# Order of the indirect transfers in the last layer's loop of a four-layer graph network: five gathers and then five scatters, in place of gather and scatter in turn

## The diff under test

In each turn of the last layer's main loop the five gathers of the group ahead are issued first; then comes the wait for the group of this turn (`ready`), then its five scatters. Before, a gather and a scatter were issued in turn, with `ready` behind the first gather. The number of transfers, their sizes, and the semaphores waited on are the same.

```diff
                 source_free(ahead)
                 mine, theirs = order(turn.ring(3)[0]), order(ahead.ring(3)[0])
-                for k in range(T):
-                    source(ahead, theirs[k], first)
-                    if k == 0:
-                        ready(turn)
-                    scatter(turn, mine[k])
+                for t in theirs:
+                    source(ahead, t, first)
+                ready(turn)
+                for t in mine:
+                    scatter(turn, t)
                 pool.sem_inc(retired, 1)
```

## What the kernel has to compute

```python
past, future = (edge_index[0], edge_index[1])     # src, dst
fwd_in = concat([x[future], x[past], edge_attr], axis=1)
flow_fwd = mlp(fwd_in, W1f, b1f, W2f, b2f)
fwd_agg = segment_sum(flow_fwd, future, n)        # destinations are sorted
bwd_in = concat([x[past], x[future], edge_attr], axis=1)
flow_bwd = mlp(bwd_in, W1b, b1b, W2b, b2b)
bwd_agg = segment_sum(flow_bwd, past, n)          # sources are in no order
return mlp(concat([fwd_agg, bwd_agg], axis=1), W1n, b1n, W2n, b2n)
```

## Where the time went without the edit

| | |
|---|---|
| median of 3 runs | 21310.87 us (21305.66 to 21319.04) |
| the profiled execution | 21230.33 us; its span in the trace 21228.4 us |
| GpSimd (POOL) busy, whole span | 15277.9 us, 72% |
| TensorE (PE) busy, whole span | 16566.3 us, 78% |
| first and last gather issue of the last layer | at 12855.7 us and 20978.4 us |
| first and last scatter issue of the last layer | at 12880.4 us and 21007.6 us |
| granted TensorE clock, 14000 to 20000 us | 0.52 |
| data moved by DMA, 14000 to 20000 us | 75 GB/s |

### Profiler output for the unedited kernel

One profiled execution on the slowest core, in us unless ns is written; L12 is line 12 of the kernel. 1 busy time (PEld: TensorE's weight loads), 2 busy tenths in 40 slices (PEclk: granted clock), 3 DMA queues, 4 the chain that ended last, 5 costly groups with the idle time before them and its releaser, 6 DMA issues.

```text
span 21228.4 us, 320077 instructions
## 1 busy us (share of the span) xinstructions
PE 16566.3 (78%) x71454; PEld 12804.8 (60%) x71454; DVE 10118.2 (48%) x33501; ACT 5075.3 (24%) x13921; POOL 15277.9 (72%) x15653
## 2 busy tenths in 40 slices
PE   0999999997777777766666667777877778778775
PEld 0677777767777777655555554555555555555553
DVE  0788888883333333466666663333333333333333
ACT  0566666650000000122222221111111111111111
POOL 0677777767777777777777776777777777777774
PEclk9999999995555555566556555555555555555555
DMA  8211111111111111122222223222222222222223
GB/s 73 33 27 27 27 27 27 27 27 17 17 17 17 17 17 17 28 41 41 41 41 41 41 41 80 75 75 75 75 75 75 75 75 74 75 75 74 75 75 113
DMA packets 1787660, 1045.44 MB, mean 49 GB/s; under 512 B 1161951, under 2 KB 1566656, under 8 KB 1787458
## 3 DMA queue, kind: packets, MB, share of 16 engines
q1 hardware_dynamic: 1241538, 593.18, 10.9%
q0 software_dynamic: 520000, 415.40, 10.4%
q10 hardware_dynamic: 26080, 36.41, 2.3%
HBM read 977.30 MB, written 102.47 MB: 51 GB/s over the span
## 4 chain that ended last, share of the span: by engine, by line
PE 37%; POOL 28%; issue 16%; DMA 13%; ACTq 2%; DVEq 1%; DVE 1%; ACT 1%; POOLq 0%; SPq 0%
POOL xs L613 18%; PE ps L732 13%; DMA arena<-flows,idx 7%; POOL flows L647 6%; DMA xs<-rows,idx 5%; PE ps L1004 5%; POOL arena L630 4%; PE ps L874 4%; PE ps L744 4%; PE ps L1002 3%; PE ps L964 3%; PE ps L719 2%; ACTq L1116 2%; PE ps L1025 1%; PE ps L1012 1%
## 5 line engine op out<-in xcount | busy, mean ns | idle before, releaser
L613 POOL DMA_INDIRECT xs<-rows,idx x6250 | 6035.1, 966 | 1935.9 <-issue 1879.0
L613 POOL DMA_INDIRECT xs<-in_x,idx x3125 | 2949.8, 944 | 1736.7 <-issue 1247.2
L630 POOL DMA_INDIRECT arena<-flows,idx x3125 | 3131.4, 1002 | 987.4 <-issue 892.2
L647 POOL DMA_INDIRECT flows<-arena,back_idx x3125 | 3104.1, 993 | 966.2 <-issue 949.4
L835 PE MATMUL ps<-onehot,arena 128*128 128x64 f32 (+1 forms) x12500 | 2747.0, 417 | 579.0 <-DVE arena L1571 579.0
L835 PEld LDWEIGHTS ps<-onehot,arena 128*128 128x128 f32 (+1 forms) x12500 | 2630.0, 324 | 729.1 <-DVE arena L1571 716.6
L732 PE MATMUL ps<-w,arena 65*128 65x256 f32 x6250 | 2896.8, 650 | 0.0
L732 PEld LDWEIGHTS ps<-w,arena 65*128 65x128 f32 x6250 | 1997.8, 332 | 654.3 <-DVE arena L1439 202.1
L1393 DVE TENSOR_TENSOR S<-ps,S 32x64 f32 (+1 forms) x1875 | 390.1, 208 | 3576.7 <-PE ps L1012 3569.6
L874 PE MATMUL ps<-ident,xs 128*64 128x128 f32 x6250 | 1401.6, 405 | 666.2 <-DMA xs<-rows,idx 664.4
L964 PE MATMUL ps<-ident,arena 128*32 128x128 f32 x3125 | 768.6, 411 | 1145.4 <-DMA arena<-flows,idx 1143.5
(11 more groups left out here) (177 smaller groups left out, 23343.9 us busy)
## 6 DMA issues: line engine op xcount, KB each, us to landing
dst_row<-in_dst_tp SPq DMA_DIRECT2D x1250, 160.0 KB
arena<-in_src_tp SPq DMA_DIRECT2D x625, 320.0 KB
xs<-rows,idx POOLq DMA_INDIRECT x6250
arena<-in_featT SPq DMA_DIRECT2D x625, 80.0 KB
xs<-in_x,idx POOLq DMA_INDIRECT x3125
arena<-flows,idx POOLq DMA_INDIRECT x3125
flows<-arena,back_idx POOLq DMA_INDIRECT x3125, 2.1
idx<-in_src SPq DMA_DIRECT2D x2500, 2.5 KB
```

The source lines that it names most:

```text
L613: pool.indirect_dma_start(xs[:, slot, t * w:(t + 1) * w], None, rows[layer][:, :], bass.IndirectOffsetOnAxis(ap=idx[:, slot, t:t + 1], axi ...
L630: pool.indirect_dma_start(xs3[:, slot, at:at + hi - lo], None, flows[slot // 2][:, :], bass.IndirectOffsetOnAxis(ap=idx[:, slot, t:t + 1], ...
L647: pool.indirect_dma_start(flows[slot // 2][:, :], bass.IndirectOffsetOnAxis(ap=back_idx[:, slot, t:t + 1], axis=0), held(slot)[:, t, :], N ...
```

## Forecast, written ahead of the run

The prediction took GpSimd's ten issues a group to bound the last layer. About 120 us from fewer changes of kind plus 5 to 9 us at the ends gave 21311 - 125 = 21186 us, shaded to 21195; range 21130 to 21320 us.

## Measured

Run time stayed within half a per cent, down by 0.29%.

| | before | after |
|---|---|---|
| median of 8 runs | 21310.9 us (21302.62 to 21319.04) | 21246.03 us (21238.8 to 21257.6) |
| ratio after / before | | 0.9971, 95% interval 0.996 to 0.9982 |
| the profiled execution | 21230.33 us | 21257.6 us |
| its first gather to its last scatter of the last layer | 8152.0 us | 8096.3 us |

The kernel is 65 us faster. The two profiled executions say the opposite as wholes: the one of before is 72 us under the fastest of its eight timed runs. The difference lies ahead of the last layer, in code that the change doesn't touch: the first gather of the last layer comes at 12855.7 us there and at 12932.7 us in the trace of after. So the two traces are compared from that gather on. There the changed kernel is 55.7 us shorter, which agrees with the 65 us of the timed runs within their interval (38 to 85 us); the 9 us between the two I do not explain.

The account below looks back on a forecast made before the run.

Parts of the forecast that it names:

- GpSimd bounds the last layer, and only the length of its issues counts.: Last layer: GpSimd's issues and 0.30 us before each fill all 4000 us, 13.0 us a group; other engines' hidden waits gain nothing.
- A change of kind costs a gather 0.03 us and a scatter 0.02 us, so that a turn saves 0.20 us and the kernel 120 us.: Main loop, last layer: ten gather/scatter changes become two, so four of each get shorter; 0.20 us over 622 turns, about 120 us.
- The ends give 5 to 9 us.: Last layer's start and end: first `ready` loses most of 5.00 us idling, last gathers land earlier; 5 to 9 us more.
- The strongest way to a slower kernel: Main loop: scatters behind five gathers land after 6.4 us; at 7.4 us, 1 us stall a turn, about 21930 us; slower 0.06.
- The likelier failure: Layer's ends: short issues come from lighter load, not order; only few microseconds gained, about 21303 us; within 0.2% 0.22.

## Review

### Why the prediction was right in its direction, and nearly twice too large

The main cause of the gain is that an indirect transfer takes GpSimd less time to issue when it follows one of its own kind. In the old order, gather and scatter in turn, the medians of a turn's ten issues add up to 9728 ns; with five gathers and then five scatters they add up to 9613 ns. A kernel in the old order whose scatters were turned into gathers, with waits, indices and addresses kept (it leaves out the last layer's backward sums), had 947 to 949 ns at every position in place of 968 to 978, and ran in 21186 us against 21310. So neither waits nor indices nor addresses are the cause, and the gathers of the changed kernel, which still scatters as much as before, are as short in the middle of a run (944 to 946 ns): that leaves the kind. What inside the issue costs it is not shown.

- *GpSimd bounds the last layer, and only the length of its issues counts.* Right. Its busy time and the 0.30 us before each issue fill the 4000 us looked at, before and after, and the time from the layer's first gather to its last scatter fell by 55.7 us, of which the issues give 46.0 and the ends 9.8.
- *A change of kind costs a gather 0.03 us and a scatter 0.02 us, so that a turn saves 0.20 us and the kernel 120 us.* The mechanism held; this term of the sum was mis-sized. The medians gave 0.115 us a turn, 72 us in the kernel. A part of the miss is rounding: between alternation and the middle of a run there are 24 and 18 ns, not 30 and 20, which makes 0.17 us a turn. The rest is a wrong assumption. The forecast put the whole price on the first issue behind a change and assumed that the remaining changes cost what they cost before. In fact a run of one kind pays more at its start, 987 ns for the first gather and 985 for the first scatter against 968 and 976 in the alternation, and a second time at 958 and 973 ns, before it comes down to 944 and 958. With runs of two and three the same values came back position by position, the sum was 9714 ns, and the kernel took 21293 us: short runs give almost nothing. A hint stood in the rows that the forecast used: the first scatter behind a run of gathers took 0.99 us, the usual one 0.98.
- *What is left of an issue's length stays as it was* (the forecast didn't speak of long issues). This was the missing term. An issue that begins while VectorE is in a 0.81 us comparison of two SBUF operands is held until that comparison is nearly over, and takes up to 1.6 us. In the new order 0.70 issues a turn were held by it, before 0.59, and all long issues together took back 0.04 to 0.05 us a turn, 25 to 29 us. Cutting the comparison in five made its part alike in both orders, 35 and 37 ns a turn where it was 203 and 156. That the cut widens the distance between the orders is not shown: the timed runs gave 72 us with it and 65 without, which their intervals don't separate. So the size of this term is read from the traces. The Trainium skill has this in "SBUF — State Buffer", section "Who interferes with whom": a VectorE instruction with two SBUF inputs contends with a GpSimd instruction that reads SBUF, and the shared ports are an exclusive lock. The traces agree with it in one direction: a gather begun 0.12 us before the comparison took 0.97 us, one begun 0.04 us after it 1.59 us. In the other direction no lock is seen: a comparison that starts while an issue is under way takes its usual 0.81 us.
- *The ends give 5 to 9 us.* Right, and a little more: 9.8 us in the trace, 4.7 at the first scatter and 5.1 among the last three groups.
- *The strongest way to a slower kernel: scatters behind a burst of gathers land later than 6.4 us.* It did not happen; the longest landing is 3.5 us, and no issue of the loop idles longer than 0.32 us.
- *The likelier failure: the short issues seen at both ends come from light load.* Refuted by the changed kernel itself: over its 622 turns the third gather takes 944 ns and the third scatter 958 ns in the median, as short as at the ends.

Forecast were 116 us of gain (21195 us), measured are 65 (21246 us, within the range of 21130 to 21320). In the trace it is 72 us from the medians and 9.8 from the ends, less 26 for the long issues, 56 us in all; the 9 us to the timed runs stay open. The reading of a few issues at the ends of the layer found the right mechanism. It could not size it: one case that it needed, a gather as first of a run behind five scatters, does not occur in the old order.

### What to carry to other kernels

Where GpSimd's issues are the bound, put indirect transfers of one kind behind each other, in long runs (five here); the first two of a run pay for the change, so runs of two and three gained next to nothing (16 us of 21310, within the noise). Then look at what VectorE runs when an issue begins: here a long instruction with two SBUF inputs held it until it was nearly over. Before cutting that instruction, count which ones follow it, as they can take over much of what it gives back (here 156 to 37 ns a turn for the comparison, but only 247 to 210 ns for all; 21286 us against 21310). When whole profiled executions contradict the timed runs, compare the stretch in which the change acts.

### What the runs showed of the hardware that was not expected

- The price of changing between indirect gather and scatter lasts over two issues: 987, 958, 944 ns for gathers and 985, 973, 958 ns for scatters; in strict alternation (968 and 976 ns) each issue is cheaper than the first of a longer run.
- The holding-up goes one way and begins almost at once. Issues that began up to 0.03 us after the start of the 0.81 us comparison kept their length; those that began 0.04 us after it were 0.65 us longer. The comparison stayed at 0.81 us in the median with an issue under way (at most 0.85 us).
- A tensor_scalar on VectorE with one tensor input in SBUF, the one-hot of 640 columns (0.55 us), also goes with longer issues when they begin in it: 0.26 us longer at 0.1 to 0.2 us after its start, 45 and 48 ns a turn in the two orders. The Trainium skill names, in "SBUF — State Buffer", section "Who interferes with whom", the 2-port modes beside the two inputs as cases in which VectorE uses the ports that it shares with GpSimd; that this instruction ran in such a mode isn't shown here.
- Five comparisons of 128 columns take 285 ns each by the profile where the one of 640 took 816 ns, and still free GpSimd earlier: in the old order the longest gather fell from 1.62 to 1.29 us.
